# New instruction orders for a two-layer graph network on one core

### What is the reference?

```python
x = x + gnn0(adj, ln(x))    # for each node the max over its first 25 neighbours, then relu([X, agg] @ W + b)
x = x + ffn0(ln(x))         # 8 experts (hidden 512, gelu), best 2 of the gate's logits, softmax of the two
x = x + gnn1(ln(x), adj)    # attention, 8 heads of 16, masked by adj, softmax over 1024 nodes, then Wo, bo
x = x + ffn1(ln(x))         # router 128->64->6, best 2 of 6 experts of three layers, softmax of the two
```

### What was edited?

Every string in ORDERS but the two shortest at the start is replaced by another order of the same steps; nothing else is touched. In the first mixture the routing (`t0` to `dest`) comes before the search of tile 1. In the whole pass the attention's first `st` comes before `gnn`, `again` and `load_res` come early, the third tile's gathers and the scatter are within the attention steps, `stack.1` comes before the first block of sorted rows (`xT.0`), and the end of the pass has `mT` and `mc` sooner and `ln.0` and `store_x` later. Cut to those places:

```diff
     "first mixture": """
-        shift load_res bias gT gnn gnn_add load_adj.0 deg.0 class.0 load_adj.1 find.0 load_adj.2 lnv.1 sq.1 ln.1 deg.1
-        class.1 find.1 load_adj.3 deg.2 class.2 t0 lg0 cha.0 rank ex.0 gather.0 dest pmax.0 scatter xs.0 xT.0 up.0
...
+        bias shift load_adj.0 load_res gT gnn gnn_add deg.0 class.0 load_adj.1 find.0 gather.0 lnv.1 sq.1 ln.1 t0 lg0
+        cha.0 rank dest deg.1 load_adj.2 pmax.0 class.1 find.1 deg.2 class.2 ex.0 find.2 scatter xs.0 xs.1 xT.0 up.0
...
     "first scores": """
-        shift take load_adj.0 deg.0 load_mask.0 class.0 gT lnv.2 sq.2 ln.2 gnn load_res gnn_add qT qk.0 find.0 mask.0
-        sp.0 lnv.1 sq.1 ln.1 qk.1 again t0 sp.1 load_mask.1 lg0 cha.0 rank ex.0 dest chb.0 load_adj.1 deg.1 class.1
-        find.1 load_adj.2 gather.0 stack.0 stack.1 deg.2 class.2 load_adj.3 find.2 s.0.0 s.0.1 load_adj.4 s.0.2 wt.0
...
+        shift take load_adj.0 deg.0 lnv.2 class.0 find.0 gather.0 sq.2 gT load_res gnn ln.2 gnn_add qT qk.0 lnv.1
+        load_mask.0 sq.1 mask.0 sp.0 ln.1 qk.1 sp.1 stack.0 t0 lg0 cha.0 pmax.0 load_adj.1 load_adj.2 rank dest ex.0
+        stack.1 scatter chb.0 wt.0 deg.1 class.1 load_mask.1 s.0.0 wc.0 s.0.1 s.0.2 find.1 s.0.3 mask.1 load_mask.2
...
     "whole": """
-        load_adj.0 load_mask.0 shift take gT gnn lnv.2 sq.2 ln.2 st.0.0.0 deg.0 class.0 load_res st.0.0.1 gnn_add
-        av.0.0.0 st.0.0.2 av.0.0.1 find.0 qT qk.0 sp.0 st.0.0.3 av.0.0.2 st.0.0.4 av.0.0.3 lnv.1 st.0.0.5 av.0.0.4
...
-        deg.7 s.1.2 av.1.1.6 scatter class.7 s.1.3 mask.2 av.1.1.7 v fina.1.1 b.0 ba.0 finb.1.1 gather.3 finc.1.1
-        load_mask.3 s.2.0 s.2.1 projt.1 projm.1 proja.1 xs.0 lnv.3 s.2.2 xs.1 xT.0 up.0 up.1 ut.0 stack.1 xT.1 s.2.3
...
-        u1.9 ln.0 store_x collect.1 y1.7 u2.8 u1.10 y1.8 acc1.7 s.7.6 s.7.7 acc1.8 u2.9 u1.11 y1.9 mparts u2.10 acc1.9
-        y1.10 u2.11 y1.11 acc1.10 acc1.11 store mT mc mix.0 mix.1
+        shift take load_mask.0 gT lnv.2 sq.2 ln.2 st.0.0.0 load_adj.0 deg.0 load_res gnn gnn_add class.0 find.0 qT
+        qk.0 sp.0 st.0.0.1 again av.0.0.0 st.0.0.2 lnv.1 av.0.0.1 st.0.0.3 av.0.0.2 st.0.0.4 av.0.0.3 st.0.0.5
...
+        find.4 st.1.0.6 av.1.0.5 st.1.0.7 load_adj.5 deg.5 load_adj.6 gather.1 pmax.1 av.1.0.6 st.1.1.0 class.5 find.5
+        deg.6 finb.0.1 finc.0.1 av.1.0.7 st.1.1.1 av.1.1.0 fina.1.0 class.6 find.6 st.1.1.2 gather.2 chb.0 av.1.1.1
+        st.1.1.3 av.1.1.2 stack.0 projt.0 finb.1.0 finc.1.0 projm.0 proja.0 st.1.1.4 av.1.1.3 s.0.0 s.0.1 s.0.2
+        st.1.1.5 wt.0 s.0.3 mask.1 scatter pmax.2 av.1.1.4 st.1.1.6 av.1.1.5 st.1.1.7 load_mask.2 s.1.0 s.1.1 s.1.2
...
+        b.0 ba.0 projm.1 proja.1 lnv.3 xs.0 xs.1 s.2.2 s.2.3 gather.3 stack.1 mask.3 xT.0 up.0 up.1 ut.0 xT.1 sq.3
...
+        y1.7 u2.8 u1.10 acc1.7 sq.0 s.7.6 s.7.7 y1.8 u2.9 u1.11 y1.9 u2.10 mparts acc1.8 acc1.9 mT y1.10 u2.11 acc1.10
+        ln.0 store_x mc y1.11 acc1.11 store collect.1 mix.0 mix.1
     """,
```

More of the change, by code:

```diff
@@ new lines @@
+        cha.0 rank dest deg.1 load_adj.2 pmax.0 class.1 find.1 deg.2 class.2 ex.0 find.2 scatter xs.0 xs.1 xT.0 up.0
+        up.1 ut.0 xT.1 up.2 ut.1 load_adj.3 load_adj.4 dn.0 deg.3 class.3 find.3 deg.4 up.3 xs.2 ut.2 dn.1 up.4 ut.3
+        dn.2 up.5 class.4 find.4 ut.4 dn.3 xs.3 xT.2 xs.4 up.6 ut.5 dn.4 up.7 ut.6 dn.5 up.8 ut.7 dn.6 ye.0 up.9 ut.8
+        dn.7 ye.1 load_adj.5 deg.5 xT.3 xs.5 up.10 ut.9 dn.8 gather.1 class.5 gather.2 up.11 ut.10 dn.9 up.12 ut.11
+        dn.10 chb.0 up.13 pmax.1 pmax.2 gather.3 ys.0 ut.12 dn.11 xT.4 ye.2 ys.1 ys.2 up.14 ut.13 dn.12 up.15 ut.14
@@ L82 @@
+        dn.13 up.16 pmax.3 ut.15 dn.14 gather.4 up.17 ut.16 find.5 load_adj.6 deg.6 class.6 find.6 dn.15 xT.5 up.18
+        ut.17 dn.16 gather.5 up.19 ye.3 ut.18 dn.17 up.20 ut.19 dn.18 up.21 ut.20 dn.19 load_adj.7 deg.7 class.7 up.22
+        load_x ye.4 ys.3 ys.4 pmax.4 gather.6 find.7 pmax.5 gather.7 lnv.0 again ut.21 dn.20 ut.22 dn.21 sq.0 dn.22
+        ye.5 ln.0 wt.0 wc.0 b.0 ba.0 pmax.6 ys.5 collect.0 mix.0 pmax.7 collect.1 mix.1 store_x
     """,
     "first scores": """
-        shift take load_adj.0 deg.0 load_mask.0 class.0 gT lnv.2 sq.2 ln.2 gnn load_res gnn_add qT qk.0 find.0 mask.0
@@ L90 @@
[L90 to L94, removed]
@@ new lines @@
+        load_mask.0 sq.1 mask.0 sp.0 ln.1 qk.1 sp.1 stack.0 t0 lg0 cha.0 pmax.0 load_adj.1 load_adj.2 rank dest ex.0
+        stack.1 scatter chb.0 wt.0 deg.1 class.1 load_mask.1 s.0.0 wc.0 s.0.1 s.0.2 find.1 s.0.3 mask.1 load_mask.2
+        s.1.0 s.1.1 s.1.2 deg.2 class.2 find.2 load_adj.3 load_adj.4 deg.3 b.0 ba.0 class.3 find.3 xs.0 xs.1
+        load_adj.5 deg.4 s.1.3 mask.2 load_mask.3 xT.0 class.4 find.4 deg.5 s.2.0 s.2.1 xs.2 up.0 up.1 ut.0 s.2.2
+        s.2.3 mask.3 load_mask.4 xT.1 up.2 ut.1 dn.0 up.3 s.3.0 load_adj.6 s.3.1 class.5 find.5 v again ut.2 dn.1 up.4
@@ new lines @@
+        ut.3 xs.3 s.3.2 s.3.3 deg.6 dn.2 up.5 gather.1 gather.2 pmax.1 class.6 find.6 s.0.4 ut.4 dn.3 xT.2 up.6 ut.5
+        dn.4 up.7 ut.6 dn.5 s.0.5 up.8 ut.7 dn.6 up.9 gather.3 s.0.6 ye.0 s.0.7 s.1.4 ut.8 dn.7 xT.3 s.1.5 s.1.6
+        load_adj.7 s.1.7 up.10 ut.9 dn.8 up.11 ut.10 dn.9 pmax.2 s.2.4 xs.4 up.12 ut.11 dn.10 s.2.5 s.2.6 up.13 ut.12
+        s.2.7 ye.1 dn.11 ys.0 ye.2 s.3.4 xT.4 up.14 ut.13 dn.12 pmax.3 up.15 ut.14 gather.4 dn.13 up.16 s.3.5 s.3.6
+        deg.7 class.7 ut.15 dn.14 up.17 find.7 ut.16 dn.15 xs.5 xT.5 up.18 ut.17 ys.1 pmax.4 s.3.7 mask.4 load_mask.5
@@ new lines @@
+        dn.16 s.4.0 up.19 ut.18 dn.17 up.20 ut.19 s.4.1 ys.2 s.4.2 s.4.3 s.4.4 s.4.5 s.4.6 s.4.7 mask.5 load_mask.6
+        dn.18 gather.5 s.5.0 up.21 ut.20 s.5.1 s.5.2 s.5.3 ye.3 ys.3 s.5.4 dn.19 s.5.5 s.5.6 s.5.7 up.22 ut.21 dn.20
+        ut.22 dn.21 dn.22 pmax.5 gather.6 pmax.6 mask.6 load_mask.7 s.6.0 s.6.1 s.6.2 s.6.3 s.6.4 s.6.5 s.6.6 load_x
+        ye.4 ys.4 lnv.0 ye.5 ys.5 s.6.7 gather.7 mask.7 s.7.0 sq.0 s.7.1 s.7.2 s.7.3 s.7.4 s.7.5 ln.0 s.7.6 s.7.7
+        mparts mT mc pmax.7 collect.0 store_x collect.1 mix.0 mix.1
@@ L107 @@
[L107 to L111, removed]
@@ L117 @@
[L117 to L121, removed]
@@ L127 @@
-        y1.10 u2.11 y1.11 acc1.10 acc1.11 store mT mc mix.0 mix.1
+        shift take load_mask.0 gT lnv.2 sq.2 ln.2 st.0.0.0 load_adj.0 deg.0 load_res gnn gnn_add class.0 find.0 qT
+        qk.0 sp.0 st.0.0.1 again av.0.0.0 st.0.0.2 lnv.1 av.0.0.1 st.0.0.3 av.0.0.2 st.0.0.4 av.0.0.3 st.0.0.5
+        av.0.0.4 st.0.0.6 qk.1 sp.1 load_adj.1 av.0.0.5 st.0.0.7 sq.1 av.0.0.6 st.0.1.0 av.0.0.7 st.0.1.1 fina.0.0
+        ln.1 t0 av.0.1.0 st.0.1.2 lg0 cha.0 av.0.1.1 finb.0.0 deg.1 load_adj.2 class.1 st.0.1.3 av.0.1.2 finc.0.0
@@ new lines @@
+        find.1 deg.2 st.0.1.4 av.0.1.3 st.0.1.5 rank ex.0 dest class.2 find.2 load_adj.3 deg.3 av.0.1.4 st.0.1.6
+        av.0.1.5 st.0.1.7 gather.0 av.0.1.6 class.3 st.1.0.0 load_adj.4 av.0.1.7 fina.0.1 st.1.0.1 av.1.0.0 st.1.0.2
+        mask.0 av.1.0.1 st.1.0.3 av.1.0.2 pmax.0 find.3 deg.4 st.1.0.4 av.1.0.3 st.1.0.5 av.1.0.4 load_mask.1 class.4
+        find.4 st.1.0.6 av.1.0.5 st.1.0.7 load_adj.5 deg.5 load_adj.6 gather.1 pmax.1 av.1.0.6 st.1.1.0 class.5 find.5
+        deg.6 finb.0.1 finc.0.1 av.1.0.7 st.1.1.1 av.1.1.0 fina.1.0 class.6 find.6 st.1.1.2 gather.2 chb.0 av.1.1.1
@@ new lines @@
+        s.0.7 pmax.3 ut.3 dn.2 up.5 ut.4 s.1.4 s.1.5 dn.3 xT.2 up.6 xs.4 lg1 ut.5 dn.4 sm smx ye.0 gather.4 gather.5
+        pmax.4 s.1.6 s.1.7 up.7 ut.6 dn.5 up.8 s.2.4 s.2.5 s.2.6 ut.7 dn.6 s.2.7 deg.7 pmax.5 up.9 ys.0 ut.8 dn.7 xT.3
+        s.3.4 s.3.5 u1.0 u1.1 class.7 up.10 cha.1 ut.9 dn.8 s.3.6 up.11 ut.10 find.7 ex.1 chb.1 dn.9 up.12 ut.11 dn.10
+        up.13 s.3.7 ut.12 ye.1 ys.1 dn.11 xT.4 mask.4 load_mask.5 up.14 s.4.0 ut.13 dn.12 wt.1 wc.1 s.4.1 s.4.2
+        gather.6 pmax.6 up.15 ut.14 dn.13 up.16 ut.15 dn.14 s.4.3 s.4.4 u2.0 gather.7 b.1 ba.1 s.4.5 up.17 s.4.6 s.4.7
@@ L133 @@
[L133 to L136, removed]
-        find.4 load_adj.5 st.1.0.6 av.1.0.5 st.1.0.7 load_adj.6 stack.0 deg.5 finb.0.1 finc.0.1 av.1.0.6 st.1.1.0
@@ L138 @@
-        pmax.1 av.1.0.7 mask.0 st.1.1.1 projt.0 class.5 fina.1.0 find.5 deg.6 gather.2 av.1.1.0 st.1.1.2 class.6
-        load_mask.1 find.6 load_adj.7 pmax.2 projm.0 proja.0 av.1.1.1 st.1.1.3 av.1.1.2 st.1.1.4 av.1.1.3 st.1.1.5
-        av.1.1.4 st.1.1.6 finb.1.0 s.0.0 s.0.1 s.0.2 s.0.3 mask.1 load_mask.2 av.1.1.5 deg.7 st.1.1.7 finc.1.0 s.1.0
-        av.1.1.6 s.1.1 s.1.2 s.1.3 mask.2 av.1.1.7 v b.0 fina.1.1 finb.1.1 ba.0 class.7 finc.1.1 load_mask.3 s.2.0
-        s.2.1 projt.1 projm.1 proja.1 s.2.2 s.2.3 lnv.3 find.7 scatter xs.0 xs.1 xT.0 up.0 up.1 ut.0 xT.1 stack.1
@@ L153 @@
-        s.7.3 acc1.4 u2.5 u1.7 s.7.4 y1.5 u2.6 acc1.5 u1.8 y1.6 acc1.6 s.7.5 ys.4 ys.5 collect.0 u2.7 u1.9 y1.7 acc1.7
-        s.7.6 s.7.7 u2.8 u1.10 y1.8 acc1.8 mparts u2.9 u1.11 y1.9 acc1.9 u2.10 y1.10 mT mc u2.11 y1.11 acc1.10 acc1.11
-        mix.0 collect.1 mix.1 store
+        shift take lnv.2 gT sq.2 st.0.0.0 ln.2 gnn load_res gnn_add load_adj.0 deg.0 class.0 qT st.0.0.1 qk.0 av.0.0.0
```

(31 more changed lines are left out.)

133 lines of the change are left out of this document (52 added, 81 removed).

### What did one profiled run look like?

The page is one execution under the profiler, slowest core; times in us unless marked ns, Lnnn a source line. Parts: engine busy times, 40 slices in busy tenths (PEclk is TensorE's granted clock), DMA queues, the critical chain, the costliest instruction groups (busy, mean ns, idle before and its releaser), DMA issues.

```text
span 2791.6 us, 44310 instructions
## 1 busy us (share of the span) xinstructions
PE 2108.6 (76%) x13857; PEld 1194.6 (43%) x13857; DVE 1793.1 (64%) x5240; ACT 1325.5 (47%) x2480; POOL 1116.8 (40%) x1207
## 2 busy tenths in 40 slices
...
GB/s 189 69 71 64 94 87 106 158 71 79 105 131 69 81 103 145 69 81 88 136 89 77 83 133 87 76 92 114 110 54 62 47 72 43 42 50 53 17 1 8
DMA packets 177888, 230.86 MB, mean 83 GB/s; under 512 B 27327, under 2 KB 123996, under 8 KB 177628
## 3 DMA queue, kind: packets, MB, share of 16 engines
...
## 4 chain that ended last, share of the span: by engine, by line
DVE 38%; PE 29%; issue 17%; DVEq 5%; POOL 4%; DMA 3%; ACT 3%; SPq 1%; POOLq 0%; ACTq 0%
DVE tmp L1197 16%; PE PY L1567 6%; PE PA L1553 6%; PE PA L1556 6%; POOL G L763 3%; DVE G L913 3%; DVE res_f L1098 2%; PE PY L1624 2%; DVE top L885 2%; DVE score L881 2%; DVEq L831 2%; PE PA L1532 2%; DVE mask L1191 1%; PE PH L1616 1%; PE PH L1609 1%
## 5 line engine op out<-in xcount | busy, mean ns | idle before, releaser
L763 POOL DMA_INDIRECT G<-table,slot_idx x792 | 826.7, 1044 | 263.7 <-issue 260.7
L1197 DVE CUSTOM_DVE_ANT_0 tmp<-PA,mask 128x1024 bf16<-128x1024 f32 x512 | 626.7, 1224 | 107.2 <-issue 107.1
L1351 ACT ACTIVATE HB<-PA 128x1024 f32<-128x1024 f32 x512 | 497.7, 1020 | 262.1 <-PE PA L1556 259.0
L1532 PE MATMUL PA<-KS,QS 96*128 96x512 bf16 x1024 | 325.4, 418 | 155.9 <-DVE MX L1197 124.4
L1553 PE MATMUL PA<-QS,KS 99*128 99x512 bf16 x1024 | 404.7, 395 | 25.8 <-ACT HB L1351 12.4
L1556 PE MATMUL PA<-identb,mask 128*128 128x128 bf16 x4096 | 408.6, 223 | 0.0
...
L1556 PEld LDWEIGHTS PA<-identb,mask 128*128 128x128 bf16 x4096 | 326.4, 100 | 134.4 <-issue 17.2
L1567 PE MATMUL PY<-HB,VS 128*32 128x512 f32 x2048 | 285.0, 630 | 0.0
L1374 ACT ACTIVATE parts<-PH,bias_T 128x512 f32<-128x512 f32 x192 | 131.8, 686 | 232.7 <-PE PH L1616 174.7
L1333 ACT ACTIVATE HB<-PH,mparts 128x128 f32<-128x128 f32 x736 | 209.2, 370 | 60.2 <-PE PH L1511 59.5
L1532 PEld LDWEIGHTS PA<-KS,QS 96*128 96x128 bf16 x1024 | 85.0, 101 | 337.3 <-DVE MX L1197 230.4
...
(9 more groups left out here) (200 smaller groups left out, 2920.3 us busy)
## 6 DMA issues: line engine op xcount, KB each, us to landing
...
```

What stands on the lines that cost most here:

```text
L763: pool.indirect_dma_start(G[:, t % 2, s, :], None, table, bass.IndirectOffsetOnAxis(slot_idx[:, t, s:s + 1], axis=0), bounds_check=ROWS - ...
L1197: ins = dve.tensor_tensor_reduce(out=junk, in0=psum(ps, step)[:, :], in1=mask[:, t, :], scale=1.0, scalar=LOWEST, op0=ALU.add, op1=ALU.max ...
L1351: act.activation(HB[:, kc % 2, 2 * pr:2 * pr + 2, :], psum(ps, key)[:, :].rearrange("p (h q) -> p h q", h=2), ACT.Exp, scale=float(D) ** - ...
L1532: ins = pe.matmul(psum(ps, step)[:, half[hf]], QS[0:SROWS, h, t * P:(t + 1) * P], KS[0:SROWS, h, half[hf]], start=True, stop=True)
```

### How long did it take before?

| | before |
|---|---|
| median of three runs | 2797.39 us |
| profiled execution's own time | 2793.45 us |
| span of its profile | 2791.6 us |
| TensorE matmul (PE) | 2108.6 us, 76% |
| VectorE (DVE) | 1793.1 us, 64% |
| ScalarE (ACT) | 1325.5 us, 47% |
| GpSimd (POOL) | 1116.8 us, 40% |
| mean granted TensorE clock | 0.897 |

### What happened to the run time?

Slower: a run takes 1.0% more time than it did.

The changed kernel takes 2821.38 us (median of four runs, 2816.32 to 2823.68) against 2796.64 us for the kernel before in the same comparison: ratio 1.0101, 95% interval 1.0076 to 1.0125. It is 1.0% slower; the forecast was 2767 us. On the chip where the last experiments ran, the same pair gave 1.0078 (1.0061 to 1.0096).

What follows compares the result with a forecast made beforehand. Middle passes were taken as nearly bound by TensorE, the two before by chains of search, routing, scatter and sorted rows. Savings of 10 + 5 + 15 = 30 us gave 2767 us, range 2715 to 2820.

Steps and rivals of the forecast that it cites:

- Better interleaving should give about 3 us a pass.: Middle passes: one `st` ahead of `gnn` and better interleaving save about 3 us a pass, 15 us over five passes.
- an earlier scatter: Middle passes: sorted rows already arrive with 0.6 us of wait, so scattering earlier saves nothing by itself.
- Routing first saves about 10 us: First mixture: taking one search like the first tile's (204.31 to 213.7 us) off the path to the scatter saves about 10 us.
- The earlier first stack saves 5 us: Scores pass: the earlier `stack.0` saves part of its single 16.1 us wait, say 5 us.
- I set the last passes at zero.: Last passes: the new order was counted as saving nothing, 0 us.
- The strongest way to slower: Gathers' searches and later `ln.0`, `store_x` add an 8.3 us stall in each of five passes, start gain unrealised: about 2840 us.

### Why was the prediction wrong?

The forecast was 2767 us, 30 us quicker; the kernel became 1.0% slower. The main cause is the string of the four whole passes: with its old order put back alone the kernel took 0.9997 of the time before, while the changed kernel took 1.0078, timed in the same way on another chip. Of the 20 us that this string costs by the passes' lengths, 18 lie in one pass, the one that searches graph 6 (311.1 instead of 293.1 us).

- **"Better interleaving should give about 3 us a pass."** This step failed. It was set beside the waits of a single light pass of the kernel before and multiplied by five, and no term of the sum stood for what the moved `pmax` steps do. In passes whose searched graph needs 97 gathers the new string neither won nor lost (287.6, 287.7 and 292.4 us against 291.4, 287.1 and 287.1). In the pass with 105 gathers VectorE came to `pmax.5` before the rows of tile 5 had landed: it stood still for 13.3 us, TensorE for 11.7 us behind it, and the pass took 311 to 314 instead of 293 us. With graphs 4 and 6 exchanged, the second whole pass took 311.6 us and the fourth 290.5: the loss goes with the graph. Not all of the 18 us is the halt: with `pmax.5` alone put back ten VectorE steps later it was gone, but the pass fell only from 311.1 to 303.3 us, and the three lighter passes rose by about 5 us each (whole kernel 1.0056, not clear of 1.0078). Where the other 10 us come from is open.
- **That gathers and the scatter moved.** The forecast spoke of an earlier scatter. GpSimd's own list (`gather`, `scatter`, `collect`) is word for word the same in every pass before and after; only the lists of the other engines moved past it. What changed for the gathers is when VectorE frees their buffer and when it asks for them. With nothing but `pmax.3` to `pmax.6` put in their new places among the score steps, the kernel before became 2.4% slower, each whole pass 301 us or longer. In its lighter passes VectorE did not halt at these steps; TensorE, out of score banks, waited 3.5, 1.6 and 2.8 us in one such pass while VectorE was busy with them (in the first of the three with the search of tile 7 as well), and its mean granted clock was 0.91 to 0.92 instead of 0.93 to 0.95. Putting `pmax.5` and `pmax.6` back into the changed kernel took the halt away but gave no time (1.0084, the lighter passes 291 to 294 us): here a place was good or bad only with the rest of its string.
- **"Routing first saves about 10 us" in the first mixture.** The 10 us were read from the four rounds of tile 0's search (204.31 to 213.7 us); the one that left the path, tile 1's, has two and took 5.8 us (220.55 to 226.38). It had run while TensorE made the router's logits, for which VectorE then waited 6.34 instead of 1.10 us. So `dest` came only 1.2 us sooner, and the scatter began at 248.6 instead of 248.3 us, because GpSimd has tile 0's 25 gathers ahead of the scatter and issues them at 1.30 us each; the chain was on GpSimd, not on VectorE. TensorE's wait for the rows was 41.3 instead of 42.8 us. With the old string of that pass alone the time did not change (1.0078), though the first two passes took 482.7 instead of 476.0 us; a small gain of the new string is possible and not shown.
- **"The earlier first stack saves 5 us" in the scores pass.** The 16.1 us wait did go, but TensorE then waited 30.2 us for the expert weights, which VectorE made only after it had halted 14.4 us for tile 0's rows. Moving that `pmax.0` behind the first scores brought `dest` 18.9 us forward, the end of the pass not at all; with the old string of this pass alone put back the kernel gained 9.7 us in these two passes (ratio 1.0051). Which step of it does so is open.
- **"I set the last passes at zero."** Mis-sized: they gave 17 us (the pass without search 13.0, the one without mixture 4.9, the last -0.7). The pass without rows, which the forecast counted with the middle ones, took 7.7 us more. In the pass without search TensorE's idle time fell from 264.3 - 240.96 = 23.3 to 251.4 - 235.33 = 16.1 us, and its mean granted clock rose from 0.95 to 0.99. In the kernel before the strings of the passes without search and without mixture alone gave 0.9958.
- **The strongest way to slower** named the gathers' searches and the late store. A wait for gathers is what happened, on VectorE and in one pass of four, not in each. The second was no loss: with the store put about 10 us sooner, a 4.5 us wait of TensorE went and another grew from 3.5 to 8.6 us.

Open: the 8 us of the third whole pass and the pass without rows. With the same strings, only the graphs or another pass altered, they took 287.5 to 294.6 and 295.0 to 303.6 us, so a part of it is scatter between runs. The lighter passes of the changed string are long where TensorE starts the first sorted rows late: 135.4 and 137.4 us behind `gnn_add` in the first two whole passes (288.2 and 289.6 us), 144.1 in the third (294.6), and 143.0 in a first whole pass of 295.5 us with graphs 4 and 7 exchanged. What delays these rows is open.
